# Merging two instruction streams by a table of run lengths

## The chip, the cores and the metric

One core of a Trainium2 chip. The time is that of one execution on the device in microseconds, the median of several runs.

## What is computed

A decoder of four layers on x of shape 4 x 512 x 128 in float32. Each layer has a self-attention, a cross-attention over a context of 77 tokens, and a feed-forward part; after each of the twelve parts the branch is added and normalised. Cut to its core:

```python
def _layernorm(x, axis=-1, eps=1e-05):
    m = jnp.mean(x, axis=axis, keepdims=True)
    v = jnp.var(x, axis=axis, keepdims=True)
    return (x - m) / jnp.sqrt(v + eps)
...
    x = _layernorm(x + _L0_attn_ref(x, L0_attn_W_attn, L0_attn_W_k2, L0_attn_W_proj), axis=-1)
    x = _layernorm(x + _L0_xattn_ref(ctx_1024, x, ...), axis=-1)
    x = _layernorm(x + _L0_ffn_ref(x, ...), axis=-1)
...
    x = _layernorm(x + _L3_ffn_ref(x, w_gate, w_up, w_down), axis=-1)
```

The parts differ: three causal or rotary attentions of 16 heads of width 8 (l0_attn, which has a second, linear attention on the prediction error, l1_attn, l3_attn), one sampling attention over 14 rows (l2_attn), four cross-attentions (l0_xattn and l3_xattn with heads of width 64, l1_xattn and l2_xattn with 16 heads of width 8), a mixture of 16 experts' projections (l0_ffn), nine gated experts (l1_ffn), a product-key memory (l2_ffn) and a feed-forward with 4-bit quantisation (l3_ffn).

## The kernel before

The four batches are two streams of two batches each: stream 0 computes batches 0 and 2, stream 1 batches 1 and 3. A stream has its own half of SBUF and of the PSUM banks (stream i has banks 4i to 4i+3) and its own semaphores, so the two never wait for each other by a signal; they meet only in the queues of the engines.

A part (a stage) is a list of `Program` objects (line 198), each with up to five Python generators, one for each engine queue: tensor (PE), scalar (ACT), vector (DVE), gpsimd (POOL) and sync (SP, which issues the loads). A generator issues some instructions, then yields a nominal time within the program's span, issues the next, and so on. What lies between two yields is called a piece here. Many pieces issue nothing, since every engine walks through the plan of the whole stage and yields at each step of it. Within a piece the engine waits for semaphores (`wait_ge`) that the stream's other engines raise, and then issues.

`track` (line 282) strings the generators of one stream and one engine together over all stages and adds up the spans, so that each piece has a nominal start. `weave` (line 293) merges the tracks of the two streams for one engine: it always takes the piece with the earlier nominal time. Stream 1's times are moved by `LAG`, 60 nominal microseconds (line 26). The result is one fixed order of instructions for each engine. The merging is done when the kernel is built; on the chip each engine works through its queue in that order.

The nominal times come from the stages: a score in an attention is 0.7 after the one before (`D1` in `attention8_plan`, line 429), a score-transposed step 0.65 (`D2`), and so on. They are constants in the source.

Places that the text speaks of:
- `fetch_batch` (line 310): SP loads x (L319), context, mask and the 2 MB of expert weights (L322). `turn_batch` (line 327): PE transposes x and the context (L354, L355, L358), ACT copies them out.
- `add_norm` (line 373): DVE adds and normalises (L385 to L395), POOL makes the reciprocal root (L403), PE transposes (L409), ACT copies (L415); at the end of a batch SP stores (L420).
- `attention8` (line 463): PE projects queries and keys (L524), DVE and POOL split them into three bfloat16 parts (L661 to L668), ACT repeats parts (L637), SP spreads them over pairs of heads in 24 transfers (L606, L608). Then 64 scores (PE, L552), each followed by the maximum over its row (DVE, L718 where causal, L721 elsewhere). The maxima are split, turned (L557), copied (ACT, L642) and put into a row of the queries by SP (L613), twice. Then come the transposed scores (PE, L569), the exponentials (ACT, L648), the mask (POOL, L691), and the values (PE, L579).
- `l3_ffn` (line 2334): DVE quantises in chains of ten short operations (L2312 to L2325); PE, ACT and DVE take turns (L2376, L2404, L2423, L2385, L2391).

A setup block ahead of the streams (line 2577) loads and quantises weights; it isn't changed.

Of the kernel before, what the change touches and what calls it, by code (L numbers as in the profile page):

```python
# [22 lines left out]
STREAMS = 2  # L23
SIGNALS = 40
LOADS = 12
LAG = 60.0

SLOTS, FILLED = 8, 6
MAX_STEP = 16
# [252 lines left out]
def track(programs, of, eng, start):  # L282

    for program in programs:
        body = of(program)
        if body is not None:
            for t in body(eng):
                assert 0 <= t <= program.span, (t, program.span)
                yield start + t
        start += program.span  # L290


def weave(tracks):

    heads = []
    for i, steps in enumerate(tracks):
        t = next(steps, None)
        if t is not None:
            heads.append((t, i, steps))
    while heads:  # L300
        head = min(heads, key=lambda h: h[0:2])
        heads.remove(head)
        t, i, steps = head
        after = next(steps, None)
        if after is not None:
            assert after >= t - 1e-6, (t, after)
            heads.append((after, i, steps))


def fetch_batch(s, t, x, batch, free):  # L310
# [2142 lines left out]
def program(nc, t, places):  # L2453

    k = Shared()
    with ExitStack() as ctx:
# [27 lines left out]
        n = t["late"].shape[1]  # L2484
# [5 lines left out]
        streams = []  # L2490
        for i in range(STREAMS):
            sems = [ctx.enter_context(nc.semaphore(f"signal{i}_{n}")) for n in range(SIGNALS)]
            s = Stream(nc, i, k.w, k.bank[4 * i:4 * i + 4], sems)
# [55 lines left out]
        with nc.allow_non_contiguous_dma("rows of a batch"):  # L2549
            with nc.Block() as block:  # L2550

                @block.tensor
                def _(pe):
                    weave([track(s.programs, lambda p: p.tensor, pe, LAG * s.index) for s in streams])

                @block.scalar
                def _(a):
                    weave([track(s.programs, lambda p: p.scalar, a, LAG * s.index) for s in streams])

                @block.vector  # L2560
                def _(v):
                    weave([track(s.programs, lambda p: p.vector, v, LAG * s.index) for s in streams])

                @block.gpsimd
                def _(g):
                    weave([track(s.programs, lambda p: p.gpsimd, g, LAG * s.index) for s in streams])

                @block.sync
                def _(sp):
                    weave([track(s.programs, lambda p: p.sync, sp, LAG * s.index) for s in streams])  # L2570

        numbers = [sem.num for s in streams for sem in s.all_sems]
        assert sorted(numbers) == list(range(min(numbers), max(numbers) + 1))
# [151 lines left out]
```

## Time and profile before

| | us |
|---|---|
| median of 3 runs | 3042.41 (3033.93 to 3052.46) |
| the profiled execution, its own time | 3028.01 |
| its span, first to last instruction | 3026.3 |
| PE busy | 2467.5 |
| DVE busy | 1779.2 |
| ACT busy | 1301.2 |
| POOL busy | 688.8 |

The mean granted TensorE clock is 0.891 of full speed. Engines are named as in the profile: PE is TensorE's matmuls, DVE VectorE, ACT ScalarE, POOL GpSimd, SP the queue that issues loads. A wait is put down to the instruction that ended it. Matmuls are pipelined and their ends are modelled, so a busy PE isn't PE at its peak.

### The profile page before, as it was taken

The numbers are of one execution on the slowest core, as the hardware profiler recorded it, in microseconds if no ns is written. First come the engines' busy times: TensorE is split into PE (matmuls) and PEld (weight loads), VectorE is DVE, ScalarE is ACT, GpSimd is POOL, SyncE is SP. The second block draws the span as 40 slices with busy tenths as digits, with TensorE's granted clock in tenths as the row PEclk, the third lists the DMA queues.
The fourth block names the chain that finished last, engine by engine and source line by source line (L and its number), as shares of the span: only waits on it lengthen the run. The fifth ranks groups of instructions, "written<-read, shape, count | busy, mean of one in ns | idle before, by whom it ended". The sixth has DMA issues, their size and how long they took to land.

```text
span 3026.3 us, 38307 instructions
## 1 busy us (share of the span) xinstructions
PE 2467.5 (82%) x12965; PEld 1261.6 (42%) x12965; DVE 1779.2 (59%) x4880; ACT 1301.2 (43%) x3060; POOL 688.8 (23%) x922
## 2 busy tenths in 40 slices
PE   4798998789987887887659888987999888778875
PEld 2333335433443585234323333353344447743242
DVE  5645436664575598744566544486357547987164
ACT  1556622344324542574424556214423344435741
POOL 2430002221112584100123200013201137830000
PEclk7899999779987999999879998988799889999987
DMA  5200001210000002200121000022001000021000
GB/s 167 48 1 1 1 1 33 59 20 16 25 30 1 1 1 57 57 1 32 30 55 20 1 1 1 1 54 56 1 22 35 14 1 1 29 57 29 1 1 7
DMA packets 43595, 73.33 MB, mean 24 GB/s; under 512 B 4420, under 2 KB 36228, under 8 KB 41608
## 3 DMA queue, kind: packets, MB, share of 16 engines
q1 hardware_dynamic: 42824, 69.60, 9.5%
q8 instruction: 103, 1.69, 0.2%
q10 hardware_dynamic: 576, 1.29, 0.1%
q14 instruction: 92, 0.75, 0.1%
HBM read 43.86 MB, written 1.05 MB: 15 GB/s over the span
## 4 chain that ended last, share of the span: by engine, by line
PE 59%; DVE 19%; ACT 10%; issue 7%; POOL 2%; DMA 1%; SPq 1%; ACTq 0%; DVEq 0%; POOLq 0%
PE psum L579 4%; PE psum L1009 4%; PE psum L2179 4%; PE psum L569 3%; PE psum L1020 3%; DVE floor_s L2278 3%; ACT PT_s L1041 2%; PE psum L1557 2%; PE psum L1374 2%; PE psum L1387 2%; DVE mx_s L721 2%; PE psum L552 2%; PE psum L833 2%; PE psum L1848 2%; PE psum L759 2%
## 5 line engine op out<-in xcount | busy, mean ns | idle before, releaser
L648 ACT ACTIVATE PT_s<-psum 128x512 f32<-128x512 f32 (+3 forms) x768 | 343.8, 500 | 242.1 <-PE psum L569 240.0
L401 POOL TENSOR_SCALAR ve<-mv 128x4 f32<-128x4 f32 x48 | 13.4, 280 | 1525.5 <-DVE mv L391 1525.3
L552 PE MATMUL psum<-KS_s,QS_s 128*128 128x512 bf16 (+3 forms) x768 | 236.1, 368 | 104.2 <-DMA KS_s<-parts_s 42.3
L2205 POOL TENSOR_TENSOR buffer<-sim_s 128x1024 f32<-128x1024 f32 x128 | 269.7, 2122 | 152.9 <-DVE floor_s L2278 87.2
L718 DVE CUSTOM_DVE_ANT_0 rest_s<-psum,packed_early 128x128 f32<-128x128 f32 (+3 forms) x512 | 224.4, 488 | 57.9 <-PE psum L552 56.3
L569 PE MATMUL psum<-QS_s,KS_s 128*128 128x512 bf16 (+3 forms) x768 | 233.2, 353 | 28.9 <-ACT PT_s L648 14.8
L579 PE MATMUL psum<-PT_s,vaug 128*9 128x512 f32 (+3 forms) x1536 | 173.5, 526 | 67.4 <-POOL PT_s L691 53.5
L691 POOL TENSOR_SCALAR_AFFINE_SELECT PT_s<-PT_s 128x128 f32<-128x128 f32 x512 | 147.5, 299 | 351.1 <-ACT PT_s L648 346.3
L2238 ACT ACTIVATE above_s<-buffer,below_s 128x1024 f32<-128x1024 f32 x128 | 145.8, 1152 | 125.8 <-PE psum L2179 90.8
L1059 ACT ACTIVATE PT_s<-psum 128x512 f32<-128x512 f32 (+1 forms) x224 | 121.2, 593 | 163.2 <-PE psum L1011 163.1
L721 DVE TENSOR_REDUCE mx_s<-psum 128x1 f32<-128x512 f32 x256 | 159.9, 687 | 37.8 <-PE psum L552 37.8
L2179 PE MATMUL psum<-packed_early,above_s 128*128 128x128 f32 x1024 | 141.9, 284 | 47.9 <-DVE floor_s L2278 40.6
L552 PEld LDWEIGHTS psum<-KS_s,QS_s 128*128 128x128 bf16 x768 | 78.3, 105 | 231.1 <-DVE mx_s L718 79.8
L2278 DVE TENSOR_SCALAR floor_s<-buffer,thr_s 128x1024 f32<-128x1024 f32 x128 | 158.3, 1268 | 10.6 <-POOL buffer L2205 8.6
L569 PEld LDWEIGHTS psum<-QS_s,KS_s 128*128 128x128 bf16 x768 | 69.9, 101 | 222.1 <-ACT PT_s L648 127.1
L2179 PEld LDWEIGHTS psum<-packed_early,above_s 128*128 128x128 f32 x1024 | 121.0, 146 | 68.3 <-issue 53.3
L2179 PE MATMUL psum<-packed_early,floor_s 128*128 128x128 f32 x1024 | 139.1, 281 | 0.0
L415 ACT COPY xT<-psum 128x512 f32<-128x512 f32 x44 | 25.8, 587 | 258.2 <-PE psum L409 258.2
L1041 ACT ACTIVATE PT_s<-psum,low_s 128x77 f32<-128x77 f32 x384 | 121.2, 387 | 5.0 <-DVE low_s L1079 4.4
L2179 PEld LDWEIGHTS psum<-packed_early,floor_s 128*128 128x128 f32 x1024 | 122.1, 146 | 0.0
L1077 DVE TENSOR_REDUCE low_s<-psum 128x1 f32<-128x512 f32 x128 | 82.5, 684 | 49.3 <-PE psum L987 48.8
L1036 ACT ACTIVATE PT_s<-psum,low_s 128x512 f32<-128x512 f32 x128 | 87.9, 692 | 46.3 <-DVE low_s L1077 46.1
(441 smaller groups left out, 4932.4 us busy)
## 6 DMA issues: line engine op xcount, KB each, us to landing
buffer<-packed_experts SPq DMA_DIRECT2D x36, 384.0 KB, 3.3
QS_s<-parts_s SPq DMA_DIRECT2D x96, 128.0 KB
KS_s<-parts_s SPq DMA_DIRECT2D x192, 64.0 KB
buffer<-packed_moe SPq DMA_DIRECT2D x4, 2048.0 KB, 8.5
buffer<-packed_cross SPq DMA_DIRECT2D x4, 2048.0 KB, 7.6
buffer<-packed_product SPq DMA_DIRECT2D x4, 1024.0 KB, 4.8
packed_early<-packed_early SPq DMA_DIRECT2D x1, 2654.0 KB, 12.5
raw_s<-packed_setup SPq DMA_DIRECT2D x1, 1840.0 KB, 7.1
```

The costliest lines, as they stand in the source:

```text
L552: pe.matmul(bank[n % 4][:, 0:n_keys], QS[:, h // 2, j * P:(j + 1) * P], KS[:, h % 2, h // 2, 0:n_keys], start=True, stop=True).then_inc(ri ...
L569: pe.matmul(bank[u % 3][:, q0_of(c):T], KS[:, h % 2, h // 2, c * P:(c + 1) * P], QS[:, h // 2, q0_of(c):T], start=True, stop=True).then_in ...
L579: mm = pe.matmul(OUT[32 * i:32 * i + 9, q0_of(c):T], vaug[:, c, 4 * g + i, :], PT[:, u % 2, i, q0_of(c):T], start=(c == 0), stop=(c == KC ...
L648: a.activation(PT[:, u // 4 % 2, i, q0_of(c):T], bank[u % 3][:, q0_of(c):T], ACT.Exp, scale=scale).then_inc(exp_done.sem, 1)
L691: g_.affine_select(out=blk, in_=blk, compare_op=ALU.is_ge, fill=0.0, base=0, pattern=[[1, P]], channel_multiplier=-1).then_inc(exp_masked. ...
L718: v.tensor_tensor_reduce(junk[:, u % 2, 0:w], bank[n % 4][:, 0:w], s.w["causal"][:, T - w:T], 1.0, -3e38, ALU.add, ALU.max, mx[:, j, h:h + ...
L721: v.tensor_reduce(mx[:, j, h:h + 1], bank[n % 4][:], AX_X, ALU.max).then_inc(scores_read.sem, 1)
L1041: ins = a.activation(junk[:, n * LC:(n + 1) * LC], tail_scores(u)[:, jj, o], ACT.Exp, bias=low[:, 0, row, col:col + 1], scale=-1.0, accum_ ...
L2179: mm = pe.matmul(CT[:, c * P:(c + 1) * P], rows[:, n % KEPT, c * P:(c + 1) * P], s.w["ident"][:], is_transpose=True, start=(h == 0 and i = ...
L2205: g.tensor_tensor(fs[:, n % 2], m[:, 0, :].unsqueeze(2).to_broadcast([P, NK, NK]), m[:, 1, :].unsqueeze(1).to_broadcast([P, NK, NK]), ALU. ...
L2238: a.activation(above[:, n % KEPT, :], total, ACT.Relu, bias=below[:, j % 2, h:h + 1]).then_inc(risen.sem, 1)
L2278: v.tensor_scalar(floor[:, n % KEPT, :], total, thr[:, j % 2, h:h + 1], thr[:, j % 2, h:h + 1], ALU.is_ge, ALU.mult).then_inc(marked.sem, 1)
```

## The change

`weave` gets a string of run lengths. It first brings each track to its first yield. Then it takes the numbers in turn: so many pieces of stream 0, so many of stream 1, so many of stream 0, and so on, until both tracks are used up. Pieces that issue nothing are counted too. The nominal times no longer decide anything, and LAG is gone. There are five tables, one for each engine, made from the durations of instructions in a profile's records. Stages, pieces, instructions, waits and buffers are the same.

```diff
-LAG = 60.0
+TURNS = {
+    "tensor": (
+        "3 3 82 3 2 4 47 10 11 4 2 4 4 4 4 4 10 8 3 4 10 6 3 2 10 4 3 4 8 7 8 4 10 2 3 4 10 4 3 4 10 7 3 4 8 6 8 2 10 8 3 2 10 6 3 2 10 4 3 "
...
+        "11 "
+    ),
+    "scalar": (
+        "9 9 235 84 84 62 9 4 4 4 13 6 6 10 3 19 4 12 15 55 15 55 15 40 13 3 3 4 1 30 1 15 2 13 2 3 4 1 20 1 12 1 12 1 24 1 25 1 11 1 18 2 "
...
+    "vector": (
+        "1 1 2 2 133 65 71 34 55 34 105 71 24 55 15 55 17 44 1 6 1 9 2 15 1 21 1 6 1 5 2 1 2 2 1 1 8 1 23 1 25 1 23 1 13 1 24 1 6 1 4 17 19 "
...
+    "gpsimd": (
+        "3 3 321 148 9 4 4 4 13 6 5 29 5 166 2 2 166 1 23 1 170 1 5 203 1 158 6 1 1 6 2 1 20 1 2 1 4 2 2 6 1 2 1 1 2 5 1 2 1 2 2 16 2 2 5 1 "
...
+    "sync": (
+        "2 2 1 1 149 149 358 358 212 212 88 1 64 151 211 207 149 153 295 209 63 149 211 208 1 4 152 152 208 208 "
+    ),
+}
...
-def weave(tracks):
-
-    heads = []
-    for i, steps in enumerate(tracks):
-        t = next(steps, None)
-        if t is not None:
-            heads.append((t, i, steps))
-    while heads:
-        head = min(heads, key=lambda h: h[0:2])
-        heads.remove(head)
-        t, i, steps = head
-        after = next(steps, None)
-        if after is not None:
-            assert after >= t - 1e-6, (t, after)
-            heads.append((after, i, steps))
+def weave(tracks, turns):
+
+    for steps in tracks:
+        next(steps)
+    for n, turn in enumerate(turns.split()):
+        for _ in range(int(turn)):
+            next(tracks[n % STREAMS], None)
+    assert all(next(steps, None) is None for steps in tracks)
...
-                    weave([track(s.programs, lambda p: p.tensor, pe, LAG * s.index) for s in streams])
+                    weave([track(s.programs, lambda p: p.tensor, pe, 0.0) for s in streams], TURNS["tensor"])
...
-                    weave([track(s.programs, lambda p: p.sync, sp, LAG * s.index) for s in streams])
+                    weave([track(s.programs, lambda p: p.sync, sp, 0.0) for s in streams], TURNS["sync"])
```

## Rows read from the trace of the kernel before

**Rows 1.** Stretches of the span: from:to, length, busy (instructions), clock, DMA, GB/s.

```profile
core 0: us, PE busy (x) PEld busy (x) DVE busy (x) ACT busy (x) POOL busy (x), PEclk, DMA share, GB/s
...
29.00:83.00 54.00, 29.37 (x94) 11.33 (x95) 33.88 (x151) 8.63 (x21) 10.65 (x12) 0.65 0.53 139
83.00:200.00 117.00, 95.72 (x696) 38.76 (x695) 57.14 (x218) 63.45 (x154) 50.91 (x138) 0.93 0.12 20
200.00:1414.00 1214.00, 1032.09 (x5342) 531.43 (x5342) 722.78 (x1901) 534.61 (x1176) 272.75 (x300) 0.90 0.09 21
1414.00:1616.00 202.00, 132.56 (x685) 67.31 (x684) 125.51 (x423) 80.25 (x271) 41.33 (x88) 0.82 0.19 39
1616.00:2953.00 1337.00, 1129.06 (x5938) 581.44 (x5938) 790.34 (x2087) 600.07 (x1405) 297.84 (x370) 0.90 0.07 17
2953.00:3026.30 73.30, 38.55 (x173) 21.92 (x169) 33.58 (x80) 10.26 (x23) 2.53 (x4) 0.73 0.02 7
sum 3026.30, PE 2467.54 PEld 1261.63 DVE 1779.22 ACT 1301.22 POOL 688.77; mean PE 352.51 PEld 180.23 DVE 254.17 ACT 185.89 POOL 98.40
```

**Rows 2.** The page: the chain that ended last, share by engine.

```profile
PE 59%; DVE 19%; ACT 10%; issue 7%; POOL 2%; DMA 1%; SPq 1%; ACTq 0%; DVEq 0%; POOLq 0%
```

**Rows 3.** Timeline of PE: start, length, instruction, in brackets the idle time before.

```profile
1241.48 0.38 PE L569 MATMUL psum<-QS_s,KS_s 128*128 128x512 bf16 x1
1245.45 0.47 PE L552 MATMUL psum<-KS_s,QS_s 128*128 128x512 bf16 x1 [3.59 <-DMA KS_s<-parts_s]
1245.71 0.63 PE L569 MATMUL psum<-QS_s,KS_s 128*128 128x512 bf16 x1
```

**Rows 4.** Timeline of ACT in the same stretch.

```profile
1240.76 1.74 ACT L648 ACTIVATE PT_s<-psum 128x512 f32<-128x512 f32 x3
```

**Rows 5.** Timeline of PE: the first and the last of 280 spells.

```profile
74.07 1.11 PE L552 MATMUL psum<-KS_s,QS_s 128*128 128x512 bf16 x3 [0.36 <-DVE mx_s L718]
...
2910.38 1.51 PE L993 MATMUL psum<-keys3x_s,qT3x_s 128*128 128x154 f32 x8 [2.65 <-DVE keys3x_s L1069]
```

**Rows 6.** Timeline of SP's queue at the start.

```profile
28.57 0.41 SPq L319 DMA_DIRECT2D x<-in_x  x1
...
42.01 0.69 SPq L606 DMA_DIRECT2D QS_s<-parts_s  x1
...
61.59 1.34 SPq L608 DMA_DIRECT2D KS_s<-parts_s  x2
69.54 0.61 SPq L613 DMA_DIRECT2D QS_s<-qk_s  x1
70.20 0.44 SPq L319 DMA_DIRECT2D x<-in_x  x1
```

**Rows 7.** Timeline of PE at the start.

```profile
47.27 2.33 PE L552 MATMUL psum<-KS_s,QS_s 128*128 128x128 bf16 x8 [9.78 <-DMA KS_s<-parts_s]
...
78.57 1.06 PE L354 MATMUL psum<-packed_early,x 128*128 128x128 f32 x4
...
83.10 1.88 PE L524 MATMUL psum<-xT,packed_early 128*128 128x512 f32 x4
```

**Rows 8.** Timeline of DVE: stream 1's split of queries ends.

```profile
89.79 0.69 DVE L668 TENSOR_TENSOR parts_s<-rest_s,parts_s 128x512 bf16<-128x512 f32 x1
```

**Rows 9.** The page: DMA issues, count, KB each, us from issue to landing.

```profile
buffer<-packed_moe SPq DMA_DIRECT2D x4, 2048.0 KB, 8.5
```

**Rows 10.** Timeline of SP's queue: the last stores of stream 0 and stream 1.

```profile
2953.01 0.40 SPq L420 DMA_DIRECT2D out_x<-x  x1
...
3022.52 0.40 SPq L420 DMA_DIRECT2D out_x<-x  x1
```

**Rows 11.** Timeline of PE: stream 1's last transposes of x.

```profile
2978.20 1.09 PE L409 MATMUL psum<-packed_early,x 128*128 128x128 f32 x4 [3.92 <-DVE x L395]
```

**Rows 12.** Two short stretches around a fall of the clock, columns as in rows 1.

```profile
1443.00:1450.00 7.00, 3.18 (x25) 2.74 (x23) 6.59 (x13) 6.98 (x44) 0.00 (x0) 1.00 0.01 2
1450.00:1457.00 7.00, 3.69 (x14) 2.22 (x14) 2.46 (x10) 3.09 (x7) 0.00 (x0) 0.53 0.00 0
```

More of the change, by code:

```diff
@@ L25 @@
 LOADS = 12
-LAG = 60.0
+TURNS = {
+    "tensor": (
[26 rows of a table added]
+    ),
+    "scalar": (
[11 rows of a table added]
+    ),
+    "vector": (
[12 rows of a table added]
+    ),
+    "gpsimd": (
+        "3 3 321 148 9 4 4 4 13 6 5 29 5 166 2 2 166 1 23 1 170 1 5 203 1 158 6 1 1 6 2 1 20 1 2 1 4 2 2 6 1 2 1 1 2 5 1 2 1 2 2 16 2 2 5 1 "
+        "220 3 4 1 133 224 1 19 1 116 3 2 64 5 274 144 9 12 9 55 5 146 1 1 7 6 2 1 20 1 2 1 4 2 3 1 2 1 1 4 1 2 1 2 2 24 2 2 1 1 1 1 "
+    ),
+    "sync": (
+        "2 2 1 1 149 149 358 358 212 212 88 1 64 151 211 207 149 153 295 209 63 149 211 208 1 4 152 152 208 208 "
+    ),
+}
 SLOTS, FILLED = 8, 6
@@ L2553, in _ @@
                 def _(pe):
-                    weave([track(s.programs, lambda p: p.tensor, pe, LAG * s.index) for s in streams])
+                    weave([track(s.programs, lambda p: p.tensor, pe, 0.0) for s in streams], TURNS["tensor"])
                 @block.scalar
                 def _(a):
-                    weave([track(s.programs, lambda p: p.scalar, a, LAG * s.index) for s in streams])
+                    weave([track(s.programs, lambda p: p.scalar, a, 0.0) for s in streams], TURNS["scalar"])
                 @block.vector
                 def _(v):
-                    weave([track(s.programs, lambda p: p.vector, v, LAG * s.index) for s in streams])
+                    weave([track(s.programs, lambda p: p.vector, v, 0.0) for s in streams], TURNS["vector"])
                 @block.gpsimd
                 def _(g):
-                    weave([track(s.programs, lambda p: p.gpsimd, g, LAG * s.index) for s in streams])
+                    weave([track(s.programs, lambda p: p.gpsimd, g, 0.0) for s in streams], TURNS["gpsimd"])
                 @block.sync
                 def _(sp):
-                    weave([track(s.programs, lambda p: p.sync, sp, LAG * s.index) for s in streams])
+                    weave([track(s.programs, lambda p: p.sync, sp, 0.0) for s in streams], TURNS["sync"])
         numbers = [sem.num for s in streams for sem in s.all_sems]
```

45 rows, old and new, of the table TURNS are left out of this document.

## The prediction

> **What bounds the kernel now.** The first view is the busy time by stretch [rows 1]. PE (TensorE) is busy for 2467.5 of 3026.3 us, and no other engine comes near: DVE has 1779, ACT 1301, POOL 689. In the two long inner stretches PE is busy for 85% and 84% of the time, so the idle time there is 1214 - 1032 = 182 us and 1337 - 1129 = 208 us. It is far looser in three short places: 54 us at the start with 29 us of work, 202 us in the middle (the change from a stream's first batch to its second) with 132.6, and the last 73 us with 38.6. The granted clock is lowest in the same three: 0.65, 0.82 and 0.73, against 0.90 elsewhere. Second, the chain that ended last [rows 2] lies 59% on PE, 19% on DVE, 10% on ACT: mostly a matter of what PE has next. So the reader is to see two serial chains of work, one per stream, that share a PE which is nearly but not quite full; what can be won by order alone is PE's 559 idle us and some clock.
>
> Third, the timeline shows what kind of idle time an order makes. At 1241.48 PE starts a score of L569 for stream 0; the next instruction in its queue is stream 1's L552, which waits for a transfer until 1245.45; stream 0's next L569 stands behind it and starts at 1245.71 [rows 3]. What that one needed, the exponentials of L648, ran from 1240.76 [rows 4], so by the semaphores it could have run 3.6 us earlier. I took every piece of the code (what lies between two yields), matched it with its instructions in the trace and with the signals it waits for, and counted the idle PE time in which the other stream's next piece had all its signals: 280 spells, 133 us, from the first to the last of [rows 5]. 34 spells are over 1 us and hold 59 us. The same count on ACT gives 200 us and on DVE 236, much of it while PE works; 195 of PE's 559 idle us lie under a spell of some engine, 18 of them in the start and the tail.
>
> **The change part by part.** No instruction is added or removed. Each queue holds the same pieces of each stream in the same order; only the merging of the two changes. Read off both rules, leaving out pieces that issue nothing, PE's queue changes stream 1788 times before and 1520 after, DVE's 908 and 676, ACT's 724 and 622, POOL's 156 and 108. The 80 pieces of SP keep their order in all but about a quarter of their places.
>
> *Start.* LAG put stream 1's first loads behind stream 0's spreading of queries and keys. SP issued stream 0's first load at 28.57, 24 spreads from 42.0 to 62.9, its first row of maxima (L613) at 69.54, and only then stream 1's load, at 70.20 [rows 6]. The table's "2 2 1 1" puts stream 1's loads right behind stream 0's, near 31: 39 us earlier. Stream 1's first PE work was at 78.57 and its projection at 83.10 [rows 7], 12.9 us after its load; so the projection can come near 44. Against that, everything queued behind the moved pieces: on PE stream 1's transposes and projection now stand ahead of stream 0's first score (47.27 [rows 7]), on DVE its split of queries ahead of stream 0's first maximum. The split ended 7.4 us after the projection began (90.5 [rows 8]), so near 51: stream 0 loses about 4 us there. The 2 MB of expert weights (8.5 us to land [rows 9]) now goes twice ahead of the spreads, which may lose a few more. And on SP stream 1's 24 spreads come before stream 0's L613, which waits for 21 us of issuing; its readers are the scores after the maxima, and part of that is hidden under maxima. The stretch holds 24.6 idle us of PE [rows 1]; that is the upper end, -8 (the 4 twice) the lower. I take 16.
>
> *Tail.* Stream 0 stores its result at 2953.01 and stream 1 at 3022.52 [rows 10]: 69.5 us with one stream. The table ends with 11 PE pieces of stream 1 in a row, which are its last transposes (L409, at 2978.20 [rows 11]) and its last stage; what came before it now runs beside stream 0. So about 44 us stay alone and 25 move under stream 0's end. PE was half busy there, so the gain is half of it, 12 (ends 0 and 25).
>
> *Between.* Of the 195 us, 177 are inside. The ends are a loss of 117 (the last rival) and a gain of 177. A table made from durations can remove a wait that is longer than its own error; of the counted PE time 59 of 133, 44%, is in spells over 1 us. I take 44% of 177, 78 us. What is late next is each stream's own chain: the remaining 364 idle us have nothing ready to run.
>
> *Clock.* At 1450 the granted clock goes from 1.00 to 0.53 [rows 12], that is to the lower of its two levels (1.2 GHz), after PE had been busy for under half of the 7 us before. The Trainium skill (TensorE: Matmul & The Clock Gate, "HAM oscillation") says that idle gaps throttle the array again, so each gap costs twice; by that rule alone every filled gap would give more than its length. The trace agrees in that the three stretches with the lowest busy share have the lowest clock. If those three ran at the 0.90 of the rest, their PE time would fall by 29.4 x (1 - 0.65/0.90) + 132.6 x (1 - 0.82/0.90) + 38.6 x (1 - 0.73/0.90) = 8 + 12 + 7 = 27 us; at PE's 59% of the chain, 16. I take 16. The ends: -16 (pairs of stages meet that leave PE emptier), and a clock of 1.0 throughout, 2467.5 x 0.11 x 0.59 = 160.
>
> Sum: 16 + 12 + 78 + 16 = 122 us off the profiled span of 3026.3 (3028.0 with what lies around it), so 2906. The median of the runs shown, 3042.4, stands 0.5% over the profiled run; scaled by that, **2920 us**, 4.0% faster.
>
> **The rivals.** *A larger gain through the clock.* All spells inside go and the clock rises with them: 16 + 12 + 177 + 100 = 305 us, about 2735; half-way there is 2830. For it: the clock loses 11% of the span, more than the counted spells. Against it: half of the spells are under 0.3 us, which no order fixed ahead of the run can meet.
>
> *A smaller gain.* Start and tail give their 28 us and new misfits cancel the rest: 3014.
>
> *Hardly a change.* The table is much the same order: SP's queue mostly stays, and the streams keep a distance of the same kind. Then only the start shows, less its losses: 3030 to 3055. Against it: PE's order differs by 268 changes of stream, and in the first batch stream 1 falls back by up to 110 us of its old timeline (its l0_xattn beside stream 0's l1_attn).
>
> *Slower, by longer runs.* An engine serves its queue in order, so a piece that is late holds everything behind it. The runs of one stream on DVE grow from 2332/908 = 2.6 to 3.4 pieces, by 1.34, on PE by 1.18. The durations are those of the old neighbourhood; transfers, the clock and each wait shift with the new one. If the spells under which PE idles grow by 1.6 in place of shrinking, that is 195 x 0.6 = 117 us more against 44 from start, tail and clock: 3115. It decides from a growth of about 1.3, which is DVE's longer run alone. Its place would be the score phases (L552, L718), where PE and DVE answer each other piece by piece. Against it: the old nominal times were off too, by enough to make 280 spells, and a measured duration is nearer than a nominal one.
>
> **How the numbers follow.** What a measurement of this kernel can tell from no change is about 0.5%, here 15 us. Forecast (2830 to 2985) 0.58; larger gain 0.13; smaller gain (2985 to 3027) 0.09; hardly a change 0.08; slower 0.12. The first three are faster, 0.80. The range from 2790 to 3045 leaves out some 0.05 below and 0.14 above; its lower part is the upper bounds of start and tail with two thirds of the inner spells and some clock, its upper part no gain inside at all.
>
> **What would show it.** Right: stream 1's first load near 31 and its projection by 50; under 50 us between the two last stores; PE's busy time within 40 us of 2467 or below, its idle time down by about 100; clock over 0.90. Wrong: PE's idle time at 500 us or more, with waits of L552 or L569 that name DVE or ACT grown; a late first score of stream 0 (after 55), which would mean that the loads moved forward are paid for by stream 0; a lower clock in the two inner stretches.

## The result, and the profile after

The changed kernel took **2770.97 us** (median of 4 runs, 2769.59 to 2778.28), the kernel before 3038.17 in the same session: ratio 0.9118, 95% interval 0.9082 to 0.9155. The forecast, 2920 (2790 to 3045), had the sign right and the size wrong: the gain is 267 us where 122 were expected.

The profiled execution took 2769.59 us, its span is 2767.8. First the stretches of that span, with the columns of [rows 1]; the cuts are at the places that answer to those of before (code behind `weave` stands 56 lines lower now: L552 is L608, L569 is L625, L319 is L375).

```profile
core 0: us, PE busy (x) PEld busy (x) DVE busy (x) ACT busy (x) POOL busy (x), PEclk, DMA share, GB/s
...
29.00:83.00 54.00, 30.11 (x91) 11.87 (x91) 32.78 (x137) 11.92 (x27) 19.57 (x18) 0.75 0.65 159
83.00:200.00 117.00, 102.67 (x770) 43.66 (x770) 61.90 (x227) 62.84 (x157) 44.92 (x140) 0.93 0.06 11
200.00:1300.00 1100.00, 969.32 (x5334) 509.18 (x5335) 724.61 (x1910) 548.22 (x1297) 266.13 (x290) 0.96 0.09 21
1300.00:1500.00 200.00, 150.22 (x815) 67.75 (x814) 152.57 (x485) 68.69 (x160) 50.95 (x103) 0.83 0.22 52
1500.00:2694.00 1194.00, 1052.69 (x5741) 546.82 (x5739) 756.43 (x2000) 587.68 (x1388) 285.60 (x355) 0.95 0.08 19
2694.00:2768.00 74.00, 40.26 (x175) 27.27 (x175) 41.91 (x102) 7.88 (x21) 3.80 (x6) 0.62 0.02 7
sum 2768.00, PE 2355.46 PEld 1216.01 DVE 1786.24 ACT 1291.19 POOL 683.71; mean PE 336.49 PEld 173.72 DVE 255.18 ACT 184.46 POOL 97.67
```

The reader is to see two things. DVE, ACT and POOL are busy for as long as before to within some 10 us, but PE for 112 us less (2467.5 to 2355.5), with the same instructions. And in the two long stretches the granted clock went from 0.90 to 0.96 and 0.95. So the 258 us that the span lost are 146 us of PE's idle time (558.7 to 412.4) and 112 us of PE's *busy* time. The second is the clock alone. The mean over the span shows how much time there was at the lower level, 1.2 GHz:

```profile
core 0: 2767.8 us, clock 0.931
```

Half speed for a share s gives a mean of 1 - s/2: 2 x (1 - 0.891) x 3026 = 660 us at the lower level before, 2 x (1 - 0.931) x 2768 = 382 after. Counted record by record, the PE work that lies in those times fell from 486 to 267 us. PE's busy time at the high level plus half of that at the low one is 2224 us before and 2222 after: the same work, less of it at half speed. That gives an account which the experiments below use: **span = 2222 + half of the PE work at the low clock + PE's idle time** (2222 + 133.5 + 412.4 = 2767.9). The sum itself holds by definition, since busy and idle time make up the span; what can fail is that the 2222 stays the same from kernel to kernel.

The chain that ended last, to be held against [rows 2]: PE's share is 51% where it was 59%, and SP's queue has 4% where it had 1%. The two can't be compared share by share: this chain could be followed back only to 282.6 us, so its shares add up to 90%, those of before to 99%.

```profile
PE 51%; DVE 19%; ACT 9%; issue 5%; SPq 4%; POOL 2%; DMA 1%; POOLq 0%; DVEq 0%; ACTq 0%
```

SP's 4% are 100 us in five places, from 449, 1135, 1358, 1439 and 1901 us on, some 20 us each: the 24 spreads of a self-attention. The first of them, 449 to 470 us of the chain, by line:

```profile
by line: SPq L664 49.2%; SPq L662 44.3%; DMA KS_s<-parts_s 16.3%; issue 4.8%; DVE parts_s L724 3.4%; SPq L658 0.1%
```

The start doesn't lie on the part of the chain that is known. SP's queue there, against [rows 6]:

```profile
31.24 7.25 SPq L375 DMA_DIRECT2D x<-in_x  x1
...
42.10 6.31 SPq L662 DMA_DIRECT2D QS_s<-parts_s  x1
...
90.02 1.33 SPq L664 DMA_DIRECT2D KS_s<-parts_s  x2
91.39 1.35 SPq L669 DMA_DIRECT2D QS_s<-qk_s  x1
```

And PE there, against [rows 7]:

```profile
45.03 3.78 PE L580 MATMUL psum<-xT,packed_early 128*128 128x512 f32 x4 [0.61 <-ACT xT L420]
52.96 2.33 PE L608 MATMUL psum<-KS_s,QS_s 128*128 128x128 bf16 x8 [4.15 <-DMA KS_s<-parts_s]
...
94.76 1.46 PE L625 MATMUL psum<-QS_s,KS_s 128*128 128x512 bf16 x3 [5.61 <-DMA QS_s<-qk_s]
```

Stream 1's load came at 31.24 and its projection at 45.03, as foretold. But the issue of that load took 7.25 us and that of the first spread 6.31; stream 0's first score moved from 47.27 to 52.96, and its first row of maxima left SP at 91.39, behind all of stream 1's spreads, where it had left at 69.54. The first L625, which needs that row, waited 5.61 us.

Last the waits behind a wrong piece, counted as for [rows 5] (an engine idles while the other stream's next piece has all its signals; a spell in the prediction): on PE 133 us before and 86 after, on ACT 200 and 42, on DVE 236 and 32.

### The profile page after: what moved, and what is told of

Same layout as the page of the kernel before. It is cut to its first block, busy times and chain, and to the rows that moved or that the text cites. A ratio compares the mean times of both kernels' runs of the same rounds, so it can differ in the third digit from the quotient of the medians.

```text
span 2767.8 us, 38290 instructions
## 1 busy us (share of the span) xinstructions
PE 2355.5 (85%) x12965; PEld 1216.0 (44%) x12965; DVE 1786.2 (65%) x4880; ACT 1291.2 (47%) x3060; POOL 683.7 (25%) x922
## 3 DMA queue, kind: packets, MB, share of 16 engines
HBM read 43.86 MB, written 1.05 MB: 16 GB/s over the span
## 4 chain that ended last, share of the span: by engine, by line
PE 51%; DVE 19%; ACT 9%; issue 5%; SPq 4%; POOL 2%; DMA 1%; POOLq 0%; DVEq 0%; ACTq 0%
PE psum L2235 4%; PE psum L635 3%; PE psum L1065 3%; DVE mx_s L777 3%; PE psum L1613 3%; PE psum L625 3%; ACT PT_s L1097 2%; PE psum L1443 2%; PE psum L1890 2%; PE psum L1904 2%; PE psum L1076 2%; DVE floor_s L2334 2%; PE psum L1900 2%; SPq L664 2%; SPq L662 2%
## 5 line engine op out<-in xcount | busy, mean ns | idle before, releaser
L704 ACT ACTIVATE PT_s<-psum 128x512 f32<-128x512 f32 (+3 forms) x768 | 333.3, 504 | 237.3 <-PE psum L625 235.4
L2261 POOL TENSOR_TENSOR buffer<-sim_s 128x1024 f32<-128x1024 f32 x128 | 262.2, 2062 | 155.1 <-DVE floor_s L2334 99.4
L608 PE MATMUL psum<-KS_s,QS_s 128*128 128x512 bf16 (+3 forms) x768 | 216.2, 373 | 65.4 <-DMA KS_s<-parts_s 32.7
L625 PE MATMUL psum<-QS_s,KS_s 128*128 128x512 bf16 (+3 forms) x768 | 200.5, 342 | 20.9 <-ACT PT_s L704 7.0
L635 PE MATMUL psum<-PT_s,vaug 128*9 128x512 f32 (+3 forms) x1536 | 164.2, 501 | 40.7 <-POOL PT_s L747 23.6
L2235 PE MATMUL psum<-packed_early,above_s 128*128 128x128 f32 x1024 | 140.7, 282 | 36.2 <-DVE floor_s L2334 24.6
L2334 DVE TENSOR_SCALAR floor_s<-buffer,thr_s 128x1024 f32<-128x1024 f32 x128 | 146.9, 1168 | 33.2 <-PE psum L2235 25.4
L608 PEld LDWEIGHTS psum<-KS_s,QS_s 128*128 128x128 bf16 x768 | 73.7, 104 | 199.1 <-DVE mx_s L774 75.8
L625 PEld LDWEIGHTS psum<-QS_s,KS_s 128*128 128x128 bf16 x768 | 64.0, 100 | 172.9 <-ACT PT_s L704 101.7
L1926 ACT ACTIVATE act_s<-psum 128x512 f32<-128x512 f32 x72 | 42.9, 598 | 149.6 <-PE psum L1900 149.6
L1065 PE MATMUL psum<-qT0x_s,kT0x_s 64*128 64x512 f32 (+1 forms) x320 | 96.5, 648 | 14.7 <-ACT PT_s L1115 12.4
```

The source lines that it names most:

```text
L608: pe.matmul(bank[n % 4][:, 0:n_keys], QS[:, h // 2, j * P:(j + 1) * P], KS[:, h % 2, h // 2, 0:n_keys], start=True, stop=True).then_inc(ri ...
L625: pe.matmul(bank[u % 3][:, q0_of(c):T], KS[:, h % 2, h // 2, c * P:(c + 1) * P], QS[:, h // 2, q0_of(c):T], start=True, stop=True).then_in ...
L635: mm = pe.matmul(OUT[32 * i:32 * i + 9, q0_of(c):T], vaug[:, c, 4 * g + i, :], PT[:, u % 2, i, q0_of(c):T], start=(c == 0), stop=(c == KC ...
L704: a.activation(PT[:, u // 4 % 2, i, q0_of(c):T], bank[u % 3][:, q0_of(c):T], ACT.Exp, scale=scale).then_inc(exp_done.sem, 1)
L1065: pe.matmul(bank[o][0:rows, :], kT[half(o), i, k0:k0 + rows], qT[half(o), i, :], start=True, stop=False, tile_position=(64 * o, 0))
L2235: mm = pe.matmul(CT[:, c * P:(c + 1) * P], rows[:, n % KEPT, c * P:(c + 1) * P], s.w["ident"][:], is_transpose=True, start=(h == 0 and i = ...
```

## The experiments

Every kernel of the first eleven is the changed one with another table; a merge by nominal times is written as a table too, so all run the same code. Two more leave the table alone. This is what they measured, the account's three terms from each one's profiled run:

| kernel | median us | ratio to before (95%) | PE idle | PE work at low clock | work at high + half of low |
|---|---|---|---|---|---|
| before | 3038 | 1 | 558.7 | 486.0 | 2224.5 |
| changed | 2771.0 | 0.9118 (0.9082 to 0.9155) | 412.4 | 266.9 | 2221.9 |
| e1 first batch | 2921.0 | 0.9603 (0.9587 to 0.9620) | 492.1 | 419.9 | 2218.3 |
| e2 second batch | 2914.8 | 0.9593 (0.9567 to 0.9618) | 492.6 | 403.2 | 2230.6 |
| e3 coarse | 3059.7 | 1.0071 (1.0050 to 1.0092) | 590.5 | 467.7 | 2231.1 |
| e4 spoiled | 3169.2 | 1.0420 (1.0400 to 1.0441) | 665.4 | 544.1 | 2233.6 |
| e5 start only | 3039.6 | 1.0011 (1.0000 to 1.0023) | 562.2 | 508.0 | 2225.0 |
| e6 PE spoiled | 2990.7 | 0.9855 (0.9838 to 0.9873) | 549.0 | 424.5 | 2230.1 |
| e7 DVE, ACT spoiled | 2995.4 | 0.9870 (0.9849 to 0.9891) | 536.8 | 471.5 | 2222.0 |
| e8 replayed | 2824.7 | 0.9312 (0.9292 to 0.9333) | 425.0 | 386.6 | 2215.4 |
| e9 an eighth | 2881.6 | 0.9485 (0.9459 to 0.9510) | 472.7 | 355.7 | 2225.7 |
| e10 replayed | 2764.5 | 0.9101 (0.9077 to 0.9125) | 387.4 | 324.6 | 2220.8 |
| e11 replayed | 2785.0 | 0.9162 (0.9139 to 0.9185) | 396.9 | 302.9 | 2228.4 |
| e12 scores twice | 2806.8 | 0.9249 (0.9207 to 0.9291) | 370.6 | 199.1 | 2333.5 |
| e13 the same, l0, stream 0 | 2769.8 | 0.9114 (0.9089 to 0.9139) | 402.4 | 243.5 | 2241.5 |

The last column stays within 10 us of 2224 in all kernels with the same PE work. No order changes that work; orders move only the other two terms.

**Where the gain sits: e1 and e2.** The table up to the place where stream 0 has ended its first batch, the old order behind it, and the reverse. SP's table of e1, then of e2:

```diff
     "sync": (
-        "2 2 1 1 149 149 358 358 212 212 88 1 64 151 211 207 149 153 295 209 63 149 211 208 1 4 152 152 208 208 "
+        "2 2 1 1 149 149 358 358 212 212 88 1 64 151 210 206 6 1 111 1 6 2 70 1 12 1 4 1 2 1 2 1 1 1 3 2 3 1 2 1 2 1 1 1 "
...
```

```diff
     "sync": (
-        "2 2 1 1 149 149 358 358 212 212 88 1 64 151 211 207 149 153 295 209 63 149 211 208 1 4 152 152 208 208 "
+        "125 2 70 1 12 1 4 1 2 1 2 1 1 1 3 2 3 1 2 1 2 1 1 1 2 1 1 1 2 1 1 1 2 1 2 1 2 1 2 1 2 1 2 1 "
...
```

> The table's order up to the place where stream 0 has ended its first batch and stream 1 its l3_xattn, from there the old order (both orders have the streams at that same distance there). Theory F (the gain is many small waits between pieces, spread over all stages, each of which also costs clock): the gain is split in proportion to the halves; stream 0's batch boundary came 129 us earlier in the changed kernel (1476 to 1347), so this kernel should take 2895 to 2910 us, with about half of each: PE idle near 485, time at the low clock near 520. Rival S (the gain is start and tail and the middle): the start is here, the tail is not; over 2960. Rival of longer-range effects (the second half profits only from what the first set up): below 2830.

> The reverse: the old order up to the same place, the table's order behind it. Theory F: 2895 to 2910 us, and the two gains of this kernel and of the one before it add up to that of the whole change (267 us) within 20. Rival S: the start's gain is missing, the tail's is here; over 2990. If the sum is under 200 or over 330, the halves are not independent and the distance between the streams must be the cause.

Measured against 3038.5: 117.5 us off with the first half, 123.7 with the second; together 241 of 267. So the gain is spread evenly over the two halves, as theory F had it. That the places where both kernels are loose (start, middle, tail) don't hold it is seen in the stretches above and in [rows 1]: of the 146 us of idle time some 118 went in the two long stretches. Both came out slower than expected, by 11 and 5 us, with 590 and 538 us at the low clock where 520 were expected, and the sum lies 6 us outside its margin: the join of the two orders costs a little, or the halves help each other a little, which wasn't followed up. Idle time is at 492 us in both, near the middle of the two kernels.

**Which stages meet, or the order of the pieces: e3.** Stage starts as in the changed kernel's trace, nominal times inside. PE's table begins:

```diff
     "tensor": (
-        "3 3 82 3 2 4 47 10 11 4 2 4 4 4 4 4 10 8 3 4 10 6 3 2 10 4 3 4 8 7 8 4 10 2 3 4 10 4 3 4 10 7 3 4 8 6 8 2 10 8 3 2 10 6 3 2 10 4 3 "
+        "3 3 32 2 2 1 1 1 2 1 1 1 1 1 1 1 1 1 1 1 1 1 1 1 2 1 1 1 1 1 1 1 1 1 1 1 1 1 2 1 1 1 1 1 "
...
```

> The stages of both streams begin where they begin in the changed kernel's trace (piecewise linear between the stage starts), but inside a stage the pieces keep their nominal times. Which stages meet is therefore that of the table, the order of the pieces inside is that of the nominal times. Theory F (the order of single pieces): hardly any of the gain is left, 2980 to 3080 us, with PE idle over 520 and low-clock time over 600. Rival A (alignment: which stages of the streams run beside each other): most of the gain is left, 2780 to 2850.

3060 us: with the table's alignment of stages and the nominal order inside them nothing is left of the gain. The rival A, in which the alignment is enough, is out. The waits behind a wrong piece are back too (PE 184 us, ACT 211, DVE 250).

**How fine the order is: e4 and e9.** The table's order with one piece moved over the next run of the other stream, at half of the changes of stream, then at an eighth. What the built tables hold is less than the 1356 and 345 moves that the expectations count. Held against the changed kernel's queues, 956 pieces in e4 and 245 in e9 are out of their place (the fewest that would have to be put back); many pieces issue nothing, and without these it is 511 and 125. The starts of e4's and of e9's PE table:

```diff
     "tensor": (
-        "3 3 82 3 2 4 47 10 11 4 2 4 4 4 4 4 10 8 3 4 10 6 3 2 10 4 3 4 8 7 8 4 10 2 3 4 10 4 3 4 10 7 3 4 8 6 8 2 10 8 3 2 10 6 3 2 10 4 3 "
+        "3 3 83 4 1 3 48 11 9 2 4 5 3 3 4 4 10 10 3 3 11 6 2 2 11 4 2 3 9 9 7 4 10 1 2 4 11 4 3 4 9 6 4 5 "
...
```

```diff
     "tensor": (
-        "3 3 82 3 2 4 47 10 11 4 2 4 4 4 4 4 10 8 3 4 10 6 3 2 10 4 3 4 8 7 8 4 10 2 3 4 10 4 3 4 10 7 3 4 8 6 8 2 10 8 3 2 10 6 3 2 10 4 3 "
+        "3 3 82 3 2 3 47 11 11 4 2 4 4 4 4 4 10 8 3 4 10 6 2 2 11 4 3 4 8 7 8 4 10 2 3 4 10 4 3 4 10 7 3 4 "
...
```

> The table's order, but on PE, DVE and ACT at half of the changes of stream one piece is moved over the next run of the other stream (the number of changes of stream stays, and so does the alignment of the stages). Theory F: the single waits come back, each with its clock: 2900 to 3050 us, PE idle over 500, low-clock time over 500. Rival A: the alignment is kept, so within 25 us of the changed kernel, 2770 to 2800. In all four kernels, if the clock theory holds, PE's busy time less half of its time at the low clock stays at 2222 us within 10, and the span is that plus half of the low-clock PE work plus PE's idle time.

> The table's order with one piece moved over the next run at an eighth of the changes of stream on PE, DVE and ACT (345 moves; the kernel with half of them had 1356 and lost 398 us, 0.29 us a move). If the loss is a matter of single misplaced pieces, each with its own small wait, it is in proportion: 345 x 0.29 = 101 us, so 2850 to 2900 us. Rival (a few critical places hold the loss, or a loss sets in only when the disorder is large): under 2810 or over 2950.

e4 took 3169 us, 120 more than the upper end of what was expected and 4% more than the kernel before. Its runs, counted as in the prediction without pieces that issue nothing, are 9% longer than the table's on PE (1396 changes of stream for 1520) and 6% on DVE. e9 took 2881.6. Per misplaced piece that issues something that is 398/511 = 0.78 us and 110.6/125 = 0.88 us: the loss is about in proportion, and nothing in these two points to a threshold. Of the 253 us that PE idles more in e4 than in the changed kernel, 237 lie under a wait of some engine behind a wrong piece. The spoiled kernel's sum over the whole span, columns as above, shows both terms of the account, PE busy for 150 us more than in the changed kernel at a clock of 0.88, and 665 us idle:

```profile
0.00:3171.00 3171.00, 2505.63 (x12965) 1284.65 (x12965) 1789.30 (x4880) 1295.73 (x3060) 685.81 (x922) 0.88 0.09 23
```

**Which queue: e6 and e7.** e4's PE table with the other queues as in the changed kernel (287 pieces that issue something are out of their place, 527 in all), and e4's kind of edit on DVE's and ACT's queues alone (233, 428 in all).

```diff
     "tensor": (
-        "3 3 82 3 2 4 47 10 11 4 2 4 4 4 4 4 10 8 3 4 10 6 3 2 10 4 3 4 8 7 8 4 10 2 3 4 10 4 3 4 10 7 3 4 8 6 8 2 10 8 3 2 10 6 3 2 10 4 3 "
+        "3 3 83 4 1 3 48 11 9 2 4 5 3 3 4 4 10 10 3 3 11 6 2 2 11 4 2 3 9 9 7 4 10 1 2 4 11 4 3 4 9 6 4 5 "
...
     "vector": (
```

```diff
     "vector": (
-        "1 1 2 2 133 65 71 34 55 34 105 71 24 55 15 55 17 44 1 6 1 9 2 15 1 21 1 6 1 5 2 1 2 2 1 1 8 1 23 1 25 1 23 1 13 1 24 1 6 1 4 17 19 "
+        "1 1 2 2 134 65 70 33 56 35 104 71 23 55 17 55 16 45 1 5 1 9 2 15 1 21 1 6 1 5 2 1 2 2 1 1 8 1 23 1 25 1 23 1 "
...
```

> As in the spoiled kernel, but only on PE's queue (one piece moved over the next run at half of its changes of stream); DVE's, ACT's, POOL's and SP's queues are the table's. If waits behind the wrong piece count alike on every queue, the 398 us lost with all three queues divide over the queues by the number of moved pieces (763 of 1408 on PE): 2940 to 3020. Rival P (PE's queue is what matters, since PE is the busiest engine): nearly the whole loss, over 3080.

> The counterpart: only DVE's and ACT's queues spoiled, PE's is the table's. If every queue counts: 2910 to 3000. Rival P: under 2840, since DVE and ACT are busy for 65% and 47% of the span only. In both, span = 2222 + half of the PE work at the low clock + PE's idle time, and a us of idle time should cost about 1.5 us of span, as over the first six kernels.

219.7 us lost with PE's queue, 224.4 with the other two: 0.77 and 0.96 us for each such piece. Together they lose 444, where e4, with all three queues, lost 398. The rival P is out: DVE, idle for a third of the span, and ACT, idle for half, need their order as much as PE does. POOL's and SP's queues weren't tested apart. What one moved piece does is seen in e6. First PE of the changed kernel around stream 1's end of a stage (L2079) and its transposes of x (L465), between stream 0's L2222:

```profile
870.84 1.16 PE L2079 MATMUL psum<-packed_late,oT_s 128*128 128x128 f32 x8 [0.46 <-ACT oT_s L2117]
...
878.73 2.94 PE L2222 MATMUL psum<-xnT_s,buffer 128*128 128x512 f32 x6 [0.87 <-ACT hid_s L2283]
881.50 0.60 PE L465 MATMUL psum<-packed_early,x 128*128 128x128 f32 x4
881.94 1.02 PE L2222 MATMUL psum<-xnT_s,buffer 128*128 128x512 f32 x2
```

Then the same pieces in e6, whose line numbers stand 18 higher:

```profile
934.16 2.94 PE L2240 MATMUL psum<-xnT_s,buffer 128*128 128x512 f32 x6 [0.87 <-ACT hid_s L2301]
936.94 1.05 PE L2097 MATMUL psum<-packed_late,oT_s 128*128 128x128 f32 x8
946.21 1.24 PE L483 MATMUL psum<-packed_early,x 128*128 128x128 f32 x4 [8.22 <-DVE x L469]
947.25 1.91 PE L2240 MATMUL psum<-xnT_s,buffer 128*128 128x512 f32 x2
```

And DVE in e6, the first and the last step of stream 1's normalisation:

```profile
938.03 0.69 DVE L459 TENSOR_TENSOR res<-x,psum 128x512 f32<-128x512 f32 x1 [10.77 <-PE psum L2097]
...
945.82 1.11 DVE L469 TENSOR_SCALAR x<-res,mv,rstd 128x128 f32<-128x128 f32 x4
```

L2097 now stands behind the six matmuls of L2240. DVE had waited 10.77 us for it, and comes to the last step of the normalisation, behind the other pieces that its own queue holds in between, only at 945.82. Stream 1's transposes (L483) keep their place on PE and wait 8.22 us for that, and stream 0's next L2240, whose signals were there by 938, waits behind them.

**The start alone: e5.**

```diff
     "sync": (
-        "2 2 1 1 149 149 358 358 212 212 88 1 64 151 211 207 149 153 295 209 63 149 211 208 1 4 152 152 208 208 "
+        "2 2 1 1 149 149 207 207 153 1 41 1 12 1 4 1 2 1 2 1 1 1 3 2 3 1 2 1 2 1 1 1 2 1 1 1 2 1 1 1 2 1 2 1 "
...
```

> The table's order only until stream 0 has ended l0_attn and stream 1 the score program of l0_attn (near 190 us in the changed kernel), the old order behind it. The prediction's step 'start' says 16 us off (bounds -8 and 24.6) plus some clock: 3015 to 3025 us. Rival (the start is a swap: stream 1 gains 20 us there, but stream 0's scores end 8 us later, 139 against 131, and its maxima wait behind stream 1's transfers on SP): within 8 us of the kernel before, 3030 to 3046.

Ratio 1.0011 (1.0000 to 1.0023): the step "start" is worth nothing, or no more than the join with the old order behind it costs. The stretches say the same: from 29 to 83 us PE idles 24.6 us before and 23.9 after. What stream 1 gains by its early load, stream 0 pays, as the rows of SP and PE above show.

**A better table: e8, e10, e11.** The durations of the changed kernel's trace, replayed. e8, e10 and e11:

```diff
     "tensor": (
-        "3 3 82 3 2 4 47 10 11 4 2 4 4 4 4 4 10 8 3 4 10 6 3 2 10 4 3 4 8 7 8 4 10 2 3 4 10 4 3 4 10 7 3 4 8 6 8 2 10 8 3 2 10 6 3 2 10 4 3 "
+        "3 3 36 1 43 1 2 1 4 4 3 1 53 2 12 5 11 6 2 5 11 4 2 3 11 3 2 2 8 4 8 6 11 2 2 2 11 4 2 4 11 1 10 4 "
...
```

```diff
     "tensor": (
-        "3 3 82 3 2 4 47 10 11 4 2 4 4 4 4 4 10 8 3 4 10 6 3 2 10 4 3 4 8 7 8 4 10 2 3 4 10 4 3 4 10 7 3 4 8 6 8 2 10 8 3 2 10 6 3 2 10 4 3 "
+        "3 3 39 1 43 1 3 1 3 3 1 1 5 2 4 1 1 2 34 1 1 2 12 1 7 9 9 2 2 3 1 4 1 2 7 2 3 3 3 5 7 1 2 1 "
...
```

```diff
     "tensor": (
-        "3 3 82 3 2 4 47 10 11 4 2 4 4 4 4 4 10 8 3 4 10 6 3 2 10 4 3 4 8 7 8 4 10 2 3 4 10 4 3 4 10 7 3 4 8 6 8 2 10 8 3 2 10 6 3 2 10 4 3 "
+        "3 3 39 1 43 1 4 2 1 1 2 1 1 1 4 2 1 2 5 1 31 1 3 2 12 1 6 2 1 7 3 1 7 2 1 3 1 3 1 1 1 1 7 1 "
...
```

> Another table: the pieces of the changed kernel's trace with their median durations and signals are replayed engine by engine; an engine that comes free takes the piece that can start first, and between two that can, the one that is behind in nominal time. If what is left in the changed kernel is still waits behind the wrong piece (its PE idles 413 us, of which 86 with the other stream's next piece ready, and more under waits of DVE and ACT): 2560 to 2690 us, PE idle under 340, low-clock time under 300. Rival (a table made from durations fits only the run they came from, and this one is no better than the first): 2740 to 2850.

> A third table. The second one, which took 2825 us, had been made with a wrong duration: PE's groups of four matmuls in one quarter of the array each (L635 and its like, 430 ns a group in the trace) stood in it with 24 ns. With that mended, with the granted clock falling after PE's idle stretches as in the traces, and with the distance of the streams varied by stage, the pieces are replayed again. If the quality of the durations is what makes a table: 2640 to 2720 us, below the changed kernel, with PE idle 330 to 390 and PE work at the low clock under 260. Rival (what is left in the changed kernel is the streams' own chains, which no order shortens): 2750 to 2830.

> As the one before, from another start of the search (PE's queue changes stream 1659 times, against 1621 there and 1520 in the changed kernel). It tells how far the result hangs on one lucky order: within 20 us of the one before if it is the durations, 60 us or more apart if it is luck.

e8, made with one wrong duration, came out 54 us slower than the changed kernel. The row it rests on, in the changed kernel's trace: eight matmuls of L635, two groups of four, in 1.05 us, while the records give a single one of this shape 593 ns (median).

```profile
100.21 1.05 PE L635 MATMUL psum<-PT_s,vaug 128*9 128x512 f32 x8
```

e10, with that mended, took 2764.5 us, 60 us better than e8, but 45 over what was expected and level with the changed kernel (0.9101, 0.9077 to 0.9125, against 0.9118, 0.9082 to 0.9155); e11 lies 20 above it. So the rival's range held. That the one duration made up those 60 us isn't shown, since e10's replay also let the clock fall after idle stretches and varied the streams' distance. e10 has the least idle time, 387 us, and still 325 us of work at the low clock against the changed kernel's 267: fewer waits don't always mean a higher clock. Two searches found no order that beats the table clearly; that none exists isn't shown.

**Does the clock follow PE's idle time: e12 and e13.** Here the order stays and only PE's work changes. e12, and in e13 the same under `if wv is None and s.index == 0`, that is in stream 0's l0_attn:

```diff
+                pe.matmul(bank[n % 4][:, 0:n_keys], QS[:, h // 2, j * P:(j + 1) * P], KS[:, h % 2, h // 2, 0:n_keys],
+                          start=True, stop=True)
                 pe.matmul(bank[n % 4][:, 0:n_keys], QS[:, h // 2, j * P:(j + 1) * P], KS[:, h % 2, h // 2, 0:n_keys],
                           start=True, stop=True).then_inc(ring_ready.sem, 1)
```

> The changed kernel, its order untouched; each of the 768 score matmuls (L608) is issued twice, the first one into the same bank with the same operands and without a signal: useless PE work, by the trace's durations at the high clock 768 x 162 ns = 124 us, put where PE waits for DVE's maxima. Theory C (the clock falls because PE idles): PE idle falls by 60 us or more, the PE work done at the low clock falls below 267 us though there is more work, and the span grows by much less than 124 us: 2800 to 2850 us. Rival (the clock does not follow PE's idle time, or PE is full): the share of low-clock work stays at 11% of the PE work or grows, and the time is 2880 us or more.

> The same only in stream 0's l0_attn (128 of the 768 matmuls, two stretches, 20 us of added work at the high clock), where the granted clock of the changed kernel is lowest: 0.60 from 49 to 79 us and 0.67 from 1340 to 1391. Theory C: the clock in both stretches rises above 0.70 and the added work is nearly free, 2765 to 2785 us. Rival: the clock there stays, and the doubled work runs at the low clock, 20 to 40 us more, 2790 to 2810.

e12 adds 112 us of useless work (2333.5 - 2221.9) and takes 36 us longer: idle time falls by 42 us, and the work at the low clock falls from 267 to 199 us though there is more work, which gives back 34 more. 112 - 42 - 34 = 36. In e13 the 20 us of added work cost nothing (2769.8 against 2771.0). The two stretches, first in the changed kernel:

```profile
49.00:79.00 30.00, 16.43 (x60) 6.23 (x60) 25.28 (x112) 4.72 (x10) 6.56 (x5) 0.60 0.60 97
1340.00:1391.00 51.00, 34.53 (x164) 19.11 (x160) 38.80 (x141) 9.81 (x22) 11.94 (x13) 0.67 0.42 99
```

and in e13:

```profile
49.00:79.00 30.00, 18.65 (x100) 10.07 (x101) 23.81 (x100) 4.83 (x10) 6.66 (x5) 0.89 0.60 95
1340.00:1391.00 51.00, 37.60 (x198) 21.54 (x197) 39.06 (x138) 8.92 (x20) 11.93 (x13) 0.80 0.43 99
```

40 and 34 more matmuls in the same time, at a clock of 0.89 and 0.80 in place of 0.60 and 0.67. The rival is out: the clock rises where PE has more to do in its waits. Idle time fell by 42 us in e12 where 60 were expected, and the sum of idle time alone doesn't set the clock, as e10 shows.

## Why the prediction was wrong

- **What bounds the kernel.** Right: two serial chains that share a PE which is nearly full, with idle time that an order makes. The account holds over thirteen kernels with the same PE work.
- **Start, 16 us (bounds -8 and 24.6).** Failed: about 0 (e5). The working named the losses, priced them at 8 us at most, and put the longest of them, stream 0's row of maxima behind stream 1's 24 spreads on SP, down as partly hidden. The rows show that row 22 us later than before and PE waiting for it; the issues that took 7.25 and 6.31 us weren't foreseen at all.
- **Tail, 12 us.** The distance fell as worked out: the first of the two last stores was issued at 2718.59, 45 us before the second (69.5 before, forecast 44). Its worth wasn't measured by itself; all of PE's idle time outside the three inner stretches, start and tail included, fell by 9 us, where the two steps had 28.
- **Between, 78 us: too small.** In the three inner stretches PE's idle time fell from 459 to 322 us, 137. A second count by the prediction's rule puts 179 us of the 459 under a spell of some engine (177 there) and 101 of the 322: 78 us, as forecast. But that is luck. "I take 44%" meant the spells over 1 us on PE, and those fell only from 63 to 52 us, the shorter ones, which it left standing, from 77 to 39; on ACT and DVE the long ones went almost whole, from 356 to 38. The step that failed is the one behind it: "the remaining 364 idle us have nothing ready to run" put all idle time outside the spells at no gain. In the inner stretches that fell from 281 to 221 us, 60 us. Its cause stays open. That waits on DVE and ACT delay a stream and are paid for later, outside the counted spells, would be a reason, but e7 speaks against it: with DVE and ACT spoiled PE idles 124 us more than in the changed kernel, and 118 of these lie under spells.
- **Clock, 16 us: the term that was most mis-sized.** It is worth about 110 us ((486 - 267)/2). With 9 from start, tail and what lies beside them, 78 and 60 from between, that is 257 of the 258 us by which the span fell. Two things went wrong. The term looked only at the three loosest stretches and let them rise to the 0.90 of the rest, while the rest itself, with 84% of the span, went to 0.96 and 0.95. And it was cut to 59% by the chain, where in the account it counts in full. The Trainium skill (TensorE: Matmul & The Clock Gate, "HAM oscillation") says that idle gaps throttle the array again, and the prediction cited it without letting it price the gaps that it filled. The trace agrees with that rule: 146 us of idle time filled came with 110 us of clock. Over the table, from the changed kernel to e4, 253 us of idle time came with 277 us more work at the low clock, 139 us of time: about 1.5 us for each idle one.
- **The rivals.** "A larger gain through the clock" (13%, from 2830 down, 2735 by its own sum) is what came about, with nearly its clock term (100) and, of the 177 us of spells that it took whole, 78. "Much the same order" fell: moves of single pieces decide. The slower rival named a real mechanism, that a late piece holds everything behind it (e4 is 4% slower than before), but took run length for its measure: the table's runs are 34% longer than before's on DVE and it gained 267 us, e4's are 6% longer than the table's and it lost 398.
- **What would show it.** Each sign of "right" came, and two of them went past it: idle time down by 146 us where 100 were named, PE's busy time far below 2467. The warning sign at the start, a first score of stream 0 after 55, stayed just below its mark (52.96), but its reason, a start that stream 0 pays for, held.
- **The range** ended at 2790, since its lower part took two thirds of the inner spells and "some clock"; with all of the clock term's upper bound, 160, in it, it would have reached the rival's 2735.

## What to carry to other kernels

Where two streams share in-order queues, the order of single pieces on every queue can decide the time: here some 0.8 to 1 us for each piece with instructions that stands one run too late or too early, on DVE and ACT as on PE, and the table made from a trace's durations orders them better than the nominal times do. Don't put the idle time in which nothing seems ready at no gain: a seventh to a fifth of it went here too (354 to 304 us in all, 281 to 221 inside). Price a filled wait of PE above its length when the granted clock is below full in many places (here it came to 1.5 to 1.75 times): split the busy time by the clock's level first, and see how much of it is work at half speed. A replay of durations is only as good as they are (one in e8's was 24 ns for some 430), so hold each cost against start-to-start times in the trace before a table is made from it.

## What the runs showed of the hardware

Useless PE work in waits can pay for itself: e13's 20 us of doubled scores were free, and e12's 112 us cost 36, since 42 fell into idle time and the granted clock rose from 0.931 to 0.950.

One DVE instruction can take three times as long beside POOL. L2334, the same operation on the same shape, while POOL had been idle for 11.28 us (its idle time ended at 2238.74), and while POOL's L2261 ran; DVE first, POOL's rows last:

```profile
2231.37 0.80 DVE L2334 TENSOR_SCALAR floor_s<-buffer,thr_s 128x1024 f32<-128x1024 f32 x1
...
1003.49 2.40 DVE L2334 TENSOR_SCALAR floor_s<-buffer,thr_s 128x1024 f32<-128x1024 f32 x1
```

```profile
1003.02 6.52 POOL L2261 TENSOR_TENSOR buffer<-sim_s 128x1024 f32<-128x1024 f32 x3 [0.92 <-DVE floor_s L2334]
...
2238.74 3.78 POOL L2261 TENSOR_TENSOR buffer<-sim_s 128x1024 f32<-128x1024 f32 x2 [11.28 <-ACT above_s L2294]
```

The Trainium skill (Trainium Architecture — The Big Picture, "What this means for kernel authors") says that the two engines share a pair of ports under an exclusive lock; the trace agrees for this operation, with 0.80 and 2.40 us. It also shows which of the two waits: the 45 of the 128 L2334 that start while a POOL L2261 runs end 0.54 to 0.58 us after that one has ended, however long it still ran, and take up to 2.45 us; the 54 that meet no POOL instruction and the 19 that start before one take 0.78 to 0.82 us. So a duration in a table depends on what the other engine does at that moment, and an order that moves the pair changes it.
